# Rounding of the quantized feed-forward weights: from a conversion to int16 on VectorE to an added constant on GpSimd

## What was changed

The divide on VectorE now multiplies the weights in place by the inverse scale and leaves float32, without rounding. GpSimd adds the constant 12582912 (1.5 times 2 to the 23), which rounds a float32 to an integer; this step stands behind the spread keys in step 17 of its list. VectorE's multiply becomes one instruction that subtracts the constant and multiplies by the scale. On VectorE the scale moves from step 6 to 3, the inverse from 11 to 5 and the divide from 12 to 6; the multiply stays at 17. The int16 buffers are gone.

```diff
-        w_int = [view(WT + 192 * m, 192).bitcast(I16).rearrange("p (a b) -> p a b", b=32) for m in range(3)]
...
             def d_w_divide(kind, m, i, n):
                 if m < 3:
                     w, wm, ws, wi = w_part(m, i)
                     dve.wait_ge(w_inverse, 3 * i + m + 1)
-                    v.tensor_tensor(w_int[m][:, :, :], w, wi.broadcast_to(W_PART), ALU.mult).then_inc(w_rounded, 1)
+                    v.tensor_tensor(w, w, wi.broadcast_to(W_PART), ALU.mult).then_inc(w_divided, 1)
 
             def d_w_multiply(kind, m, i, n):
                 if m < 3:
                     w, wm, ws, wi = w_part(m, i)
                     dve.wait_ge(w_rounded, 3 * i + m + 1)
-                    v.tensor_tensor(w, w_int[m][:, :, :], ws.broadcast_to(W_PART), ALU.mult).then_inc(wT_quant, 1)
+                    v.scalar_tensor_tensor(w, w, -MAGIC, ws.broadcast_to(W_PART), ALU.add, ALU.mult)\
+                        .then_inc(wT_quant, 1)
...
-                attention(A0, [(0, d_norm), (2, d_w_max), (6, d_w_scale), (8, d_turn_values), (9, d_mask),
-                               (9, d_max), (9, d_shift), (11, d_w_inverse), (12, d_sums), (12, d_w_divide),
+                attention(A0, [(0, d_norm), (2, d_w_max), (3, d_w_scale), (5, d_w_inverse), (6, d_w_divide),
+                               (8, d_turn_values), (9, d_mask), (9, d_max), (9, d_shift), (12, d_sums),
                                (16, d_norm_out), (17, d_w_multiply), (17, d_gate_out), (18, d_add),
                                (19, d_f_stats)], enter_a0)],
...
+            def b_w_round(kind, m, i):
+
+                if m < 3:
+                    w = w_part(m, i)[0]
+                    pool.wait_ge(w_divided, 3 * i + m + 1)
+                    p.tensor_tensor(w, w, magic[:, :].unsqueeze(2).broadcast_to(W_PART), ALU.add).then_inc(w_rounded, 1)
+
             run_lanes(pool, SLOTS0, [
                 attention(X0, [(7, b_rsqrt), (14, b_bias)]),
-                attention(A0, [(8, b_rsqrt), (12, b_bias), (17, b_keys)])])
+                attention(A0, [(8, b_rsqrt), (12, b_bias), (17, b_keys), (17, b_w_round)])])
```

More of the change, by code:

```diff
@@ L313, in link @@
             eng.wait_ge(chain, links[chain])
-        w_max, w_scale, w_inverse, w_rounded = map(sem, ("w_max", "w_scale", "w_inverse", "w_rounded"))
+        w_max, w_scale, w_inverse, w_divided, w_rounded = map(
+            sem, ("w_max", "w_scale", "w_inverse", "w_divided", "w_rounded"))
         wT_quant, wT_turned, wT_copied = sem("wT_quant"), sem("wT_turned"), sem("wT_copied")
@@ L413, in key_rows, with w_part @@
             return bank[l][1][j * L:(j + 1) * L, :].rearrange("p (c k) -> p c k", k=L)
+        def w_part(m, i):
+            return [a.rearrange("p (i b) c -> p i b c", i=NT)[:, i] for a in
+                    (w_nat[m], wmax[:, m], wsc[:, m], winv[:, m])]
         def halves(ap):
@@ L1527, in d_add @@
                     .then_inc(s["x_updated"], 1)
-            def w_part(m, i):
-                return [a.rearrange("p (i b) c -> p i b c", i=NT)[:, i] for a in
-                        (w_nat[m], wmax[:, m], wsc[:, m], winv[:, m])]
             def d_w_max(kind, m, i, n):
```

## The program it belongs to

```python
def lpbq_dequant(w):
    O, I = w.shape
    qmax = 2.0 ** (W_BITS - 1) - 1.0                 # W_BITS = 4
    wb = w.reshape(O, I // BLOCK, BLOCK)             # BLOCK = 32
    s = jnp.maximum(jnp.max(jnp.abs(wb), axis=-1, keepdims=True) / qmax, 1e-12)
    wq = jnp.clip(jnp.round(wb / s), -qmax - 1.0, qmax) * s
    return wq.reshape(O, I)

x = act_qdq(x)
up = act_qdq(x @ lpbq_dequant(w_up).T)
gate = act_qdq(x @ lpbq_dequant(w_gate).T)
...
return o @ lpbq_dequant(w_down).T

x = x + _L0_xattn_ref(_layernorm(x, axis=-1), ctx_1024, ctx_1024, ...)
x = x + _L0_attn_ref(_layernorm(x, axis=-1), ...)
x = x + _L0_ffn_ref(_layernorm(x, axis=-1), L0_ffn_w_gate, L0_ffn_w_up, L0_ffn_w_down)
...
```

## Where the time went without the edit

| | before |
|---|---|
| time, median of 3 runs | 1524.1 us (1523.59 to 1524.49) |
| the profiled execution | 1526.27 us |
| its span in the trace | 1524.5 us |
| mean granted TensorE clock | 0.992 |
| PE busy, whole span | 1456.4 us (96%) |
| DVE (VectorE) busy | 881.9 us (58%) |
| ACT (ScalarE) busy | 730.7 us (48%) |
| POOL (GpSimd) busy | 508.1 us (33%) |
| divide, line 1556, 12 times | 18.9 us |
| multiply, line 1562, 12 times | 6.5 us |
| spread keys on POOL, line 2009, 16 times | 31.1 us |

### Profiler output for the unedited kernel

The page is one execution under the profiler, slowest core; times in us unless marked ns, Lnnn a source line. Parts: engine busy times, 40 slices in busy tenths (PEclk is TensorE's granted clock), DMA queues, the critical chain, the costliest instruction groups (busy, mean ns, idle before and its releaser), DMA issues.

```text
span 1524.5 us, 32958 instructions
## 1 busy us (share of the span) xinstructions
PE 1456.4 (96%) x12566; PEld 1119.0 (73%) x12566; DVE 881.9 (58%) x1909; ACT 730.7 (48%) x1799; POOL 508.1 (33%) x701
## 2 busy tenths in 40 slices
PE   6999998998999999999998998999999999999998
PEld 5877776446877777777775776588868877885887
DVE  5987997489646666666666888442234224323322
ACT  5887777488635555555554887322122212221211
POOL 2444552001026965976657888000000000000000
PEclk9999999999999999999999999999999999999999
DMA  8000000006222163146210000124404421441230
GB/s 309 22 7 3 1 1 22 0 0 181 69 114 77 47 229 107 49 165 234 55 48 2 2 1 2 49 101 154 146 0 151 153 96 49 146 160 47 101 141 14
DMA packets 60520, 124.13 MB, mean 81 GB/s; under 512 B 5008, under 2 KB 15760, under 8 KB 57872
## 3 DMA queue, kind: packets, MB, share of 16 engines
q1 hardware_dynamic: 60432, 122.94, 23.3%
HBM read 108.24 MB, written 14.68 MB: 81 GB/s over the span
## 4 chain that ended last, share of the span: by engine, by line
PE 77%; POOL 9%; DVE 7%; issue 4%; ACT 2%; DMA 1%; DVEq 0%; SPq 0%; POOLq 0%; ACTq 0%
PE ps L997 24%; PE ps L560 18%; PE ps L792 5%; PE ps L566 5%; PE ps L786 4%; PE ps L1048 4%; PE ps L814 3%; POOL R L2091 2%; POOL R L2073 2%; PE ps L802 2%; PE ps L825 2%; PE ps L909 2%; PE ps L764 1%; POOL R L2065 1%; PE ps L661 1%
## 5 line engine op out<-in xcount | busy, mean ns | idle before, releaser
L997 PE MATMUL ps<-R 128*128 128x256 f32 x1792 | 388.6, 380 | 3.4 <-DVE R L1915 3.4
L997 PEld LDWEIGHTS ps<-R 128*128 128x128 f32 x1792 | 340.5, 190 | 51.7 <-issue 6.4
L560 PE MATMUL ps<-R 128*128 128x128 f32 (+1 forms) x1344 | 306.0, 387 | 1.8 <-ACT R L1112 0.9
L560 PEld LDWEIGHTS ps<-R 128*128 128x128 f32 x1344 | 190.6, 195 | 109.7 <-issue 104.7
L2073 POOL TENSOR_TENSOR R<-R,c_inv 128x1024 f32<-128x1024 f32 x64 | 121.0, 1891 | 121.6 <-DVE c_inv L1801 121.6
L1320 ACT ACTIVATE R<-ps,c_nmx 128x257 f32<-128x257 f32 x256 | 118.0, 474 | 60.5 <-DVE c_nmx L1790 60.5
L1765 DVE COPY R<-ps 128x512 f32<-128x512 f32 x128 | 87.8, 686 | 77.2 <-PE ps L814 75.8
L792 PE MATMUL ps<-x_wv,R 128*128 128x256 f32 x512 | 131.3, 380 | 0.0
L2162 POOL TENSOR_SCALAR g_ve<-g_mv 128x4 f32<-128x4 f32 x4 | 0.9, 237 | 332.6 <-DVE g_mv L1864 332.5
L1312 ACT ACTIVATE R<-ps 128x512 f32<-128x512 f32 x64 | 38.2, 597 | 136.5 <-PE ps L792 136.5
L1392 ACT ACTIVATE R<-R,ffn_s 128x256 f32<-128x256 f32 x32 | 16.3, 508 | 167.4 <-DVE R L1922 167.4
(11 more groups left out here) (225 smaller groups left out, 2503.7 us busy)
## 6 DMA issues: line engine op xcount, KB each, us to landing
R<-quadrant_sums SPq DMA_DIRECT2D x32, 1024.0 KB, 6.8
R<-in_f_hq SPq DMA_DIRECT2D x32, 768.0 KB, 4.5
R<-in_ctxT SPq DMA_DIRECT2D x64, 257.0 KB, 2.7
R<-in_f_hq SPq DMA_DIRECT2D x8, 1024.0 KB, 8.8
quadrant_sums<-R SPq DMA_DIRECT2D x8, 1024.0 KB, 8.2
R<-in_ctxT SPq DMA_DIRECT2D x16, 256.0 KB, 3.6
k_ahead<-R SPq DMA_DIRECT2D x16, 256.0 KB, 3.7
R<-k_ahead SPq DMA_DIRECT2D x16, 256.0 KB, 3.1
```

The lines of the kernel that those rows point to most:

```text
L560: r = mm(dst, w[:, ki, fo * P:(fo + 1) * P], src[:, ki, :], start=(ki == 0), stop=(ki == KI - 1))
L997: r = mm(ps[:, 4 * (g % 2) + bk, half * HALF:(half + 1) * HALF], f_wr[g % 3][:, w, ki * P:(ki + 1) * P], src[:, k, ki, :], start=(ki == 0) ...
```

## Measured

About level: a run takes 0.2% less time than it did.

The changed kernel took 1520.98 us (median of 15 runs, 1517.01 to 1524.76) against 1523.62 us for the kernel before (15 runs, 1521.71 to 1527.43). The ratio is 0.998 with a 95% interval of 0.9971 to 0.9988: faster by about 3.0 us, with 1.8 to 4.4 us in the interval. Forecast was 5.5 us.

What follows compares the result with a forecast made beforehand. VectorE's in-order list was taken to hold TensorE back, with TensorE's own work the next limit. At most 7.2 us off the chain, limited by TensorE and less the moved divide's cost, gave net 5.5 us: 1518.6 us, between 1515.0 and 1523.0 us.

Steps and rivals of the forecast that it cites:

- The divide is long only through its neighbour, and falls to about 0.5 us: VectorE's divide waits for GpSimd's spread keys; at step 6 twelve fall from median 1.76 to 0.5 us, saving 13 to 15 us.
- At most 7.2 us come off the end, by the divide's 9.7 us on the chain of waits: Self-attention stage: the chain of waits holds 9.7 us in five divides; 2.5 us stay, so at most 7.2 us come off.
- TensorE as the next limit, with 0.6 us of waits left in a round and so 2 us won: TensorE, busy 29.25 of 32.0 us, allows 2.8 us; keeping 0.6 us leaves about 2 us in each middle round.
- The sum: The forecast's reckoning from VectorE's saving, the chain's 7.2 us and TensorE's limit, against the moved divide's 0.5 us: net 5.5 us.
- The divide's 0.5 us, now ahead of the gated output: On VectorE, the moved divide's 0.5 us precedes the gated output TensorE waits for, and counts against the gain.
- net 5.5 us: Whole kernel: the gain forecast after setting the divide's new place against what comes off, giving 1518.6 us.
- GpSimd's added work is harmless and the bias does not reach the shift: Twelve GpSimd additions, about 1.1 us each, fall in idle time; the bias moves towards VectorE's shift, which has 1.7 us spare.
- The way to a slower kernel: Divide and multiply beside GpSimd's inverse root, delayed bias meeting the shift: 0.9 us lost against 0.6 won per tile, 1528 us; slower 0.07.

## Review

### Why the direction was right and the size too large

**The main cause of the outcome.** The kernel became faster because VectorE's divide no longer stands beside GpSimd's spread keys. Before, one divide started 0.19 us behind the start of the 1.89 us spread keys and took 2.11 us; the median of the twelve was 1.758 us against a shortest of 0.495 us. In its new place it takes 0.548 us. With the divide alone moved by one step in the kernel before, 13 tiles of the self-attention stage took 98.8 us instead of 104.0 us. With only the order of VectorE's steps changed to the new one, the rounding still done by an int16 divide and nothing added to GpSimd, the kernel took 0.9973 of the time before (0.9962 to 0.9984), against 0.998 (0.9971 to 0.9988) for the whole change. The other half of the change, the rounding on GpSimd, shows no gain.

The Trainium skill states a rule for this in "SBUF — State Buffer", section "Who interferes with whom": a VectorE instruction with two SBUF inputs contends with a GpSimd instruction that reads SBUF, the port pair they share is an exclusive lock, and it depends on the order of issue which of them waits. The trace agrees for the divide, which stood until the keys had ended. In the other direction it agrees that GpSimd is held up, but does not show the full wait: an instruction of the inverse root grew from 0.57 to 0.74 us, by 0.17 us, beside a multiply that ran for 0.31 us more.

**The divide is long only through its neighbour, and falls to about 0.5 us: right.** Twelve divides went from 18.9 to 6.5 us, 12.4 us less where 13 to 15 us were forecast.

**At most 7.2 us come off the end, by the divide's 9.7 us on the chain of waits: it held, but as a loose bound.** The kernel gained 3.0 us by its times, and the stage 2.6 us from its first row maximum to the first weight. Five divides on the chain had taken 1.6 to 2.1 us each. Even with the divide left out altogether, in the new order with int16, the kernel was 7.5 us faster than before (ratio 0.9951; 5.3 to 9.4 us), less than the 9.7 us that the chain gave the divides. When they went, other work that had been just behind them moved onto the chain.

**TensorE as the next limit, with 0.6 us of waits left in a round and so 2 us won: this is the step that failed.** The two middle rounds gained 1.0 us (32.33 to 31.31 us) and 1.3 us (32.08 to 30.82 us). TensorE, busy 29.3 us in the first of them, stayed idle for 2.0 us and not for 0.6 us. The sum put at nothing that the change also moves the inverse from step 11 to step 5, ahead of the norm. Between VectorE's blocked divide and TensorE's own work lies another limit, the loop from the mask over maximum, shift and norm statistics on VectorE, the inverse root on GpSimd and the normed tile on ScalarE, back to TensorE's scores. On the chain of waits after the change GpSimd's inverse root holds 10.3% of the stage and the normed tile 5.9%. The inverse now lies in that loop: the norm statistics start 0.75 us after the shift instead of 0.61 us. With the inverse alone moved behind the norm, 13 tiles took 98.9 us instead of 101.0 us, and the two middle rounds 30.62 and 30.14 us, which is 1.7 and 1.9 us less than before and close to the 2 us of the forecast. The limit of 29.25 us for TensorE's own work was about right: with no quantizing at all a round took 29.3 us, TensorE busy 28.2 us of it.

That order did not make the kernel faster (0.9986), since its last round lost 3.0 us, by a multiply that fell beside the spread keys and by a lower TensorE clock just after. The changed kernel misses the same collision by 0.5 us (multiply at 229.58 us, keys at 230.11 us). The prediction did not consider the last round, and that it went well there was luck.

**What the sum also left out: the scale.** The change moved the scale from step 6 to step 3, and there it runs beside GpSimd's added rounding and the bias. Twelve scales went from 1.5 to 6.0 us. VectorE's busy time therefore fell by only 6.7 us over the whole kernel (881.9 to 875.2 us). The same section of the Trainium skill names tensor_scalar among the operations that can take the port shared with GpSimd in one of their fast modes. The trace agrees: a scale of 12 columns started 0.09 us behind the rounding and ended with it, 0.76 us later. How much of the added 4.5 us reaches the end stays open. The order with the inverse behind the norm had the stalled scale too (0.514 us median) and needed 98.9 us for 13 tiles, against 98.8 us for the kernel with the divide alone moved and a scale of 0.163 us, so it seems to be little. Moving the scale one step later did free it (0.166 us), but that place was worse: 13 tiles took 3.4 us longer, because scale and inverse then stood between the shift and the norm.

**The divide's 0.5 us, now ahead of the gated output: named, and about as large as assumed.** The forecast gave it no price of its own; between its 7.2 us and its net 5.5 us lie 1.7 us. With and without the divide, in the new order with int16, the stage took 114.3 and 112.0 us from its first row maximum to the first weight: 2.3 us, or 0.2 us for each divide of 0.548 us.

**GpSimd's added work is harmless and the bias does not reach the shift: right.** The addition took 0.83 us, forecast 1.1 us from a bias of 1.05 us that was itself held up; the shift kept its 0.692 us, and the bias fell from 0.94 to 0.73 us on average.

**The way to a slower kernel** was named as divide and multiply back to back beside the inverse root. That effect is real (0.46 us for 0.21 us and 0.74 us for 0.57 us in one tile), but it takes back a part of the gain and does not outweigh it.

### What to carry to other kernels

When an instruction's longest run is several times its shortest, look at what the other engine started just before it, and move the step by a slot before moving the work to another engine: here the move was worth 3 us and the change of engine nothing that could be measured. Then price each place in the order by the loop it lies in, not by busy time: a scale of 0.17 us between shift and norm, with the inverse waiting for it, made 13 tiles 3.4 us longer than a scale of up to 0.76 us ahead of the mask. And check each place in the last round too, where other work stands between the steps: a multiply that missed its gap by 0.09 us took 1.7 us longer and cost TensorE 3.04 us of idle time.

### What the runs showed of the hardware that was not expected

A VectorE instruction of only 12 columns can be held until GpSimd's instruction ends, just as a large one: the scale took 0.109 us (median) in the kernel before, and up to 0.764 us beside GpSimd's rounding of 384 columns.

TensorE's granted clock differed between profiles in stretches where the engine had the same work. Three such stretches stand here, as windows: us, busy us of PE, PEld, DVE, ACT and POOL, granted clock, DMA share, GB/s. At 1.00 TensorE stays at the 2.4 GHz level throughout; below that a part of the window was at 1.2 GHz.

Between 112 and 120 us, ahead of the first row maximum of the stage, in the kernel before, in the changed kernel, and with the int16 divide in the new order:

```profile
112.00:120.00 8.00, 6.30 (x91) 5.27 (x91) 5.93 (x12) 4.50 (x12) 3.06 (x7) 0.79 0.01 2
```

```profile
112.00:120.00 8.00, 6.30 (x104) 5.33 (x102) 6.22 (x15) 5.39 (x15) 3.21 (x7) 1.00 0.01 2
```

```profile
112.00:120.00 8.00, 6.55 (x93) 5.21 (x94) 4.88 (x12) 4.55 (x13) 2.16 (x3) 0.79 0.01 2
```

In all three TensorE had just stood idle for 1.7 us, until 113.4 to 113.9 us. The last two have the same order on VectorE, so the new order does not decide it.

Between 240 and 260 us, while TensorE turns the weights, the clock was 0.83 in the profiles of the kernel before and the changed kernel, 1.00 with the int16 divide in the new order. The windows of the last two:

```profile
240.00:260.00 20.00, 15.05 (x118) 12.38 (x116) 14.59 (x34) 14.92 (x30) 2.39 (x4) 0.83 0.14 40
```

```profile
240.00:260.00 20.00, 14.44 (x141) 11.12 (x123) 16.20 (x38) 16.70 (x33) 2.78 (x4) 1.00 0.14 40
```

In the first of the two the last weight is turned 14.5 us after the first (239.8 to 254.3 us), in the second 12.0 us (240.2 to 252.2 us). Between 245 and 250 us TensorE was busy 2.42 us in both.

The third stretch is the last round, where the order with the inverse behind the norm fell to 0.79 between 228 and 236 us after TensorE had been idle for 3.04 us, while the kernel with the divide alone moved stayed at 1.00 after 2.91 us.

One profile of each does not tell whether the kernel or the run decides this. It is as large as most effects of this study, so neither the span nor the time of a single mark is safe; the time between two marks inside the stage, with the granted clock of that stretch beside it, is safer.
